# Middle phase with the router's columns stationary, and additions of GpSimd in eight pieces in the last phase

### What is the reference?

```python
# layer 1, on x [8, 512, 256]; E = 8 experts, 8 heads of 64
xn = layernorm(x)
# attention branch
xn1 = layernorm(xn, ln1_g, ln1_b)
pot = xn1 @ w_pot + b_pot                  # 2 columns: V and gamma
gamma = softplus(pot[..., 1]) + 0.1
h = xn + bk_core_diag(pot[..., 0], gamma) @ w_bk + b_bk
qkv = layernorm(h, ln2_g, ln2_b) @ w_qkv + b_qkv       # [256, 3 * 512]
h = h + hebbian_scan(q, k, v, gamma) @ w_out + b_out
h = h + gelu(layernorm(h, ln3_g, ln3_b) @ w_ff1 + b_ff1) @ w_ff2 + b_ff2
# experts
r_in = xn * rsqrt(mean(xn ** 2) + 1e-6) * D ** -0.5 * router_scale
logits = r_in @ router_w                   # 8 columns, top 2 of 8
moe = combine(top_k(softmax(logits), 2), experts(xn))
return x + h + moe
```

### Which lines change?

In the middle phase the ten columns become the stationary side and the turned tokens stream past, 512 at a time; the result, ten partitions by 512 tokens, is copied to SBUF (`lgT`) by ScalarE and turned back by TensorE in four small transposes. This runs one batch behind. In the last phase each addition of GpSimd is done in eight pieces of 128x128 elements, and the splitting of w_qkv starts with the two pieces that the q columns need; those of k and v follow after the first transposes.

```diff
+        def lgt(b):
+            return (lgps, cp)[b % 2][0:E + 2, 1, :]
...
+                def logit_rows(b):
+                    act.wait_ge(lt_done, b + 1)
+                    A(lgT[:, b % 2, :], lgt(b), ACT.Copy).then_inc(lt_ready, 1)
+
                 for b in range(B):
+                    act.wait_ge(tp_ready, b + 1)
+                    if b >= 2:
+                        act.wait_ge(lt_done, b - 1)
+                    A(yT[:, b % 2, :, :], tp[:, b % 2, :, :], ACT.Copy).then_inc(yT_ready, 1)
                     if b >= 2:
                         logits(b - 2)
-                    act.wait_ge(tp_ready, b + 1)
-                    A(yT[:, b % 2, :, :], tp[:, b % 2, :, :], ACT.Copy).then_inc(yT_ready, 1)
+                    if b >= 1:
+                        logit_rows(b - 1)
                 logits(B - 2)
+                logit_rows(B - 1)
                 logits(B - 1)
...
+                def logit_rows(b):
+                    pe.wait_ge(yT_ready, b + 1)
+                    if b >= 2:
+                        pe.wait_ge(lt_ready, b - 1)
+                    for c in range(C):
+                        last = M(lgt(b), proj[:, c, :], yT[:, b % 2, c, :], start=(c == 0), stop=(c == C - 1))
+                    last.then_inc(lt_done, 1)
+
                 def logits(b):
-                    pe.wait_ge(yT_ready, b + 1)
+                    pe.wait_ge(lt_ready, b + 1)
                     if b >= 2:
                         pe.wait_ge(lg_copied, b - 1)
                     for j in range(J):
-                        for c in range(C):
-                            last = M(lgv(b)[:, j, :], yT[:, b % 2, c, j * P:(j + 1) * P], proj[:, c, :], start=(c == 0), stop=(c == C - 1))
+                        last = nc.tensor.transpose(lgv(b)[:, j, :], lgT[:, b % 2, j * P:(j + 1) * P], ident[0:E + 2, 0:E + 2])
                     last.then_inc(lg_done, 1)
...
                     if b + 1 < B:
                         turn(b + 1)
-                    logits(b)
+                    logit_rows(b)
+                    if b >= 1:
+                        logits(b - 1)
+                logits(B - 1)
...
         def piece(i):
-            return i // 3, slice(i % 3 * N, (i % 3 + 1) * N)
+            return i % C, slice(i // C * N, (i // C + 1) * N)
...
                 def add_bout(b):
                     pool.wait_ge(xh2_ready, b + 1)
-                    Q.tensor_tensor(own(b), own(b), mid_dim(bout[:, :], J), ALU.add).then_inc(bout_added, 1)
+                    for t in range(b * J, (b + 1) * J):
+                        for half in halves:
+                            Q.tensor_tensor(y_all[:, t, half], y_all[:, t, half], bout[:, half], ALU.add).then_inc(bout_added, 1)
...
-                        st.link(Q.tensor_tensor(own(b - 1), own(b - 1), mid_dim(bf2[:, :], J), ALU.add))
+                        for j in range(J):
+                            for half in halves:
+                                last = Q.tensor_tensor(y_all[:, (b - 1) * J + j, half], y_all[:, (b - 1) * J + j, half], bf2[:, half], ALU.add)
+                        st.link(last)
                         pool.wait_ge(x_in, 16 * b)
-                        Q.tensor_tensor(own(b - 1), own(b - 1), ost[:, :, :], ALU.add).then_inc(res_ready, 1)
+                        for j in range(J):
+                            for half in halves:
+                                last = Q.tensor_tensor(y_all[:, (b - 1) * J + j, half], y_all[:, (b - 1) * J + j, half], ost[:, j, half], ALU.add)
+                        last.then_inc(res_ready, 1)
...
-                for i in range(PIECES):
-                    c, part = piece(i)
-                    A(Wqh[:, c, part], Wqkv[:, c, part], ACT.Copy).then_inc(qkv_first, 1)
+                def round_weights(first, end):
+                    for i in range(first, end):
+                        c, part = piece(i)
+                        A(Wqh[:, c, part], Wqkv[:, c, part], ACT.Copy).then_inc(qkv_first, 1)
+
+                round_weights(0, C)
                 for kind, n in shares(-1, 0):
                     if (kind, n) == ("qk", 0):
+                        round_weights(C, PIECES)
                         act.wait_ge(qkv_low, PIECES)
...
                     elif kind == "qk":
                         if n == 0:
                             pe.wait_ge(xT2_ready, C * (b + 2))
-                            pe.wait_ge(qkv_low, PIECES)
+                        if b < 0:
+                            pe.wait_ge(qkv_low, C if n < HP else 2 * C)
...
                         if n == 0:
-                            ve.wait_ge(bout_added, b)
+                            ve.wait_ge(bout_added, 2 * J * b)
...
+                low_weights(0, C)
                 for c in range(C):
                     share("t2", -1, c)
+                low_weights(C, PIECES)
```

More of the change, by code:

```diff
@@ L1202, in phase_middle @@
         lgp = lgps[:, 0, :]
+        lgT = rows_area[0:E + 2, :].rearrange("p (k n) -> p k n", k=2)
+        assert GR * P == 2 * N
         def lgv(b):
-            return lgps[:, b % 2, 0:J * (E + 2)].rearrange("p (j e) -> p j e", e=E + 2)
+            return lgps[:, 0, b % 2 * J * (E + 2):(b % 2 + 1) * J * (E + 2)].rearrange("p (j e) -> p j e", e=E + 2)
+        def lgt(b):
+            return (lgps, cp)[b % 2][0:E + 2, 1, :]
         c_ready, w_in, var2_ready, rs2_ready = sem("c3_ready"), G["routing_in"], sem("var2_ready"), sem("rs2_ready")
@@ L1209, in phase_middle @@
         tp_ready, yT_ready, lg_done, lg_copied = sem("tp3_ready"), sem("yT_ready"), sem("lg3_done"), sem("lg3_copied")
+        lt_done, lt_ready = sem("lt_done"), sem("lt_ready")
         proj_ready, sums_done = sem("proj_ready"), sem("sums_done")
@@ L1909, in wait_freed @@
             eng.wait_ge(freed[w % 2], w // 2 + 1)
-        def own(b):
-            return y_all[:, b * J:(b + 1) * J, :]
         with nc.Block() as block:
@@ L1944, in _ @@
                 Q = nc.gpsimd
+                halves = (slice(0, P), slice(P, D))
                 def gather(b):
@@ L2128, in share @@
                     elif kind == "v" or kind == "vl":
+                        if b < 0:
+                            pe.wait_ge(qkv_low, PIECES)
                         for i, (x, wq) in enumerate(((xT2h, Wqh), (xT2l, Wqh), (xT2h, Wql))):
@@ L2284, in _, with low_weights @@
                 ve.sem_inc(xh2_ready, 1)
[L2285 to L2288, removed]
+                def low_weights(first, end):
+                    for i in range(first, end):
+                        c, part = piece(i)
+                        ve.wait_ge(qkv_first, i + 1)
+                        V.tensor_tensor(Wql[:, c, part], Wqkv[:, c, part], Wqh[:, c, part], ALU.subtract).then_inc(qkv_low, 1)
+                low_weights(0, C)
                 for c in range(C):
                     share("t2", -1, c)
+                low_weights(C, PIECES)
                 differences(0)
```

### What did one profiled run look like?

One profiled execution on the slowest core, in us unless ns is written; L12 is line 12 of the kernel. 1 busy time (PEld: TensorE's weight loads), 2 busy tenths in 40 slices (PEclk: granted clock), 3 DMA queues, 4 the chain that ended last, 5 costly groups with the idle time before them and its releaser, 6 DMA issues. The chain is left out here.

```text
span 2147.8 us, 28361 instructions
## 1 busy us (share of the span) xinstructions
PE 1954.3 (91%) x9056; PEld 1149.0 (53%) x9056; DVE 1326.5 (62%) x4014; ACT 787.8 (37%) x1425; POOL 411.5 (19%) x387
## 2 busy tenths in 40 slices
PE   7878999999999999866499999998899999999997
PEld 6734444444444444436255556665456656656656
DVE  6544655646465656673788888873665565565353
ACT  5023444445445444531233333333333333333322
POOL 2120000000000000422422221122231332232121
PEclk9688999999999999975599999999999999999998
DMA  9163232322323231328211111112001010010010
GB/s 311 65 184 104 73 109 64 117 84 95 93 93 109 77 120 31 87 96 313 91 53 45 45 45 45 49 47 65 16 15 35 20 44 25 20 45 20 20 40 30
DMA packets 108496, 163.44 MB, mean 76 GB/s; under 512 B 21304, under 2 KB 69400, under 8 KB 108232
## 3 DMA queue, kind: packets, MB, share of 16 engines
q1 hardware_dynamic: 90040, 114.50, 16.7%
q0 software_dynamic: 14096, 43.01, 6.6%
q10 hardware_dynamic: 4224, 4.19, 0.7%
HBM read 108.14 MB, written 52.97 MB: 75 GB/s over the span
## 5 line engine op out<-in xcount | busy, mean ns | idle before, releaser
L1030 DVE TENSOR_REDUCE nm<-MX 128x2 f32<-128x1024 f32 x256 | 312.8, 1222 | 278.5 <-PE MX L913 278.0
L829 ACT ACTIVATE PT<-EX 128x512 f32<-128x512 f32 x512 | 277.7, 597 | 93.2 <-PE EX L901 90.6
L1673 PE MATMUL gp<-gate,xT 128*128 x568 | 258.5, 598 | 0.7 <-ACT xT L1619 0.6
L2210 DVE TENSOR_TENSOR pm<-S,wd 128x512 f32<-128x512 f32 (+3 forms) x256 | 113.6, 485 | 116.6 <-PE S L2083 116.4
L1673 PEld LDWEIGHTS gp<-gate,xT 128*128 128x128 f32 x568 | 103.5, 192 | 104.8 <-issue 104.8
L901 PEld LDWEIGHTS EX<-Qs,Ks 50*128 50x128 f32 x512 | 48.3, 185 | 180.5 <-issue 88.2
L926 PE MATMUL AV<-PT,V 128*32 128x512 f32 x1024 | 137.6, 609 | 0.8 <-ACT OT L864 0.6
L901 PE MATMUL EX<-Qs,Ks 50*128 50x512 f32 x512 | 129.4, 502 | 9.0 <-ACT PT L829 4.6
L1681 PE MATMUL yp<-lin,hidT 128*128 x568 | 134.5, 380 | 1.8 <-ACT hidT L1636 1.8
L913 PE MATMUL MX<-Ks,Qs 48*128 48x512 f32 x512 | 116.8, 451 | 18.0 <-DVE nm L1030 17.8
L1594 POOL DMA_INDIRECT xt<-scratch_xs,token_of x71 | 71.6, 1009 | 313.5 <-PE txp L1658 309.9
(11 more groups left out here) (395 smaller groups left out, 3438.9 us busy)
## 6 DMA issues: line engine op xcount, KB each, us to landing
W<-in_W POOLq DMA_DIRECT2D x16, 1024.0 KB, 7.1
scratch_parts<-parts SPq DMA_DIRECT2D x32, 512.0 KB, 3.8
Qs<-scratch_parts SPq DMA_DIRECT2D x192, 64.0 KB, 2.2
Ks<-scratch_parts SPq DMA_DIRECT2D x192, 64.0 KB, 2.2
scratch_ys<-ysb SPq DMA_DIRECT2D x71, 128.0 KB, 1.7
gate<-in_gate SPq DMA_DIRECT2D x16, 512.0 KB, 11.9
x_all<-in_x SPq DMA_DIRECT2D x8, 512.0 KB, 8.5
Wt<-in_Wt SPq DMA_DIRECT2D x8, 512.0 KB, 6.2
```

The costliest lines, as they stand in the source:

```text
L829: A(PT[:, t % 2, 2 * p + e, :], EX[:, (4 * t + 2 * p + e) % 3, :], ACT.Exp).then_inc(e_done, 1)
L1030: v.tensor_reduce(nm[:, g % 2, :, s], MX[:, :, :], AX.X, ALU.max, negate=True).then_inc(max_taken, 1)
L1673: mm = M(gp[:, g, :], xT[:, c, :], gate[:, c, ds(e, 1), g * HID:(g + 1) * HID].squeeze(1), start=(c == 0), stop=(c == C - 1))
L2210: V.tensor_tensor(pm[:, t % 2, e, 0:n], S[:, (2 * t + e) % 3, 0:n], weights(b, c), ALU.mult).then_inc(p_ready, 1)
```

### What were the times without the change?

| | |
|---|---|
| median of 3 runs | 2154.94 us (2153.08 to 2154.98) |
| profiled execution, own time and span | 2149.58 us, 2147.8 us |
| busy share PE, PEld, DVE, ACT, POOL | 91%, 53%, 62%, 37%, 19% |
| stretch 976 to 998 us (middle phase) | PE busy 21.94 of 22.00 us, PEld 21.84, DVE 0.00, granted clock 0.50 |
| stretch 1067 to 1075 us (experts) | PE busy 8.00 of 8.00 us, granted clock 1.00 |
| PE on DVE's pm (L2083 <- L2210), 1480 us to the end | 24.4 us in 20 waits, longest 2.5 us |
| GpSimd's 128x256 addition (L1609) | 739 ns, median |
| GpSimd's 128x1024 additions (L1966, L1980, L1982) | 2389, 2370 and 2672 ns, medians |

### What did the forecast say?

The prediction took one chain to bound the kernel, paced by TensorE in the middle phase. Savings of 7.5 + 0.5 + 2.5 = 10.5 us gave 2144.5 us, range 2138 to 2151.

### What happened to the run time?

New time over old: 0.9886, so faster.

| | before | after |
|---|---|---|
| median | 2154.76 us (6 runs, 2153.08 to 2158.27) | 2130.94 us (6 runs, 2124.83 to 2137.81) |
| ratio, 95% interval | | 0.9886 (0.9866 to 0.9906) |
| profiled execution, own time and span | 2149.58 us, 2147.8 us | 2126.69 us, 2124.9 us |

The change is 23.8 us faster, where 10.5 us were forecast. All three parts of the sum pointed the right way, and all three were too small.

What follows compares the result with a forecast made beforehand.

Steps and rivals of the forecast that it cites:

- three parts of the sum: Savings forecast: 7.5 us until the logits are ready, 0.5 us net at the last phase's start, 2.5 us over eight batches.
- The bound of the middle phase: Middle phase: TensorE sets the pace at 5.0 us per batch, VectorE sits 30.5 us, and savings move everything behind.
- The price of a streamed batch: Middle phase at full clock: a batch costs 1.1 + 1.8 + 0.45, some 3.3 us.
- When the clock rises: Middle phase: half clock until about 968 us; two slow batches cost 2 us, six fast give back 10, tail takes 1.
- The start of the last phase: Before the first projection: TensorE's wait ends 1.7 us earlier, the next power is held back 1.2 us; 0.5 us net.
- The short additions: Last phase: GpSimd's smaller pieces let VectorE's subtractions in between; 2.5 us allowed over eight batches.
- GpSimd's longer total still ends before the experts are added: Last phase: GpSimd's additions take 7.5 us for 4.8, yet end before the experts are added.
- The other side: Middle phase: clock stays at half, the phase loses 8 to 9 us, kernel about 2161 us; slower was given 0.10.
- the first term: Middle phase: logits ready 7.5 us earlier, through streamed passes at a clock that rises to full.

### Why was the prediction wrong?

The kernel became 23.8 us faster, not 10.5. Two causes make it: the stretch up to the routing logits is 11.9 us shorter because TensorE's clock is granted in full during most of it (1.00 from 966 to 989 us), and the batches of the last phase, with the end behind them, lose 12.6 us because GpSimd's short additions let VectorE through before TensorE runs out of work. The start of the last phase adds 1.8 us; the first layer and the routing, which the change does not touch, were 3.3 us longer in the trace of after.

- **The bound of the middle phase: right.** The prediction read that TensorE sets the pace, 5.0 us a batch, and that VectorE's 30.5 us of waiting pass every saved microsecond on. With the new middle phase alone the kernel took 2144.79 us, 11.3 us less than the 2156.12 us of the kernel before that was timed beside it.

- **The price of a streamed batch: right.** 3.3 us at full clock was forecast, 3.18 us measured.

- **When the clock rises: the term was mis-sized.** The prediction charged two batches at half clock and a longer tail, and so came to 7.5 us (its own terms, 10 less 2 less 1, make 7); the stage saved 11.9. The clock rose during the first four streamed passes, which took 2.51 us (1.89 us once the clock was full), and none of the eight batches cost more than before. The clock is the cause: the old order with 118 useless columns streamed beside the ten, with as many weight loads as before, also got the clock from 0.50 to 1.00 and took 2140.51 us, 15.6 us less than the 2156.12 us of the kernel before. Before the clock rose TensorE had turned and streamed without a gap for 5.6 us (959.56 to 965.20, at 0.50); in the kernel before, with ten columns a pass, it was busy for 36.94 of 37.00 us (961 to 998) and stayed at 0.50. So the profile's busy share did not foretell the rise. What the clock goes by was not shown further than this: it rose with 512 and with 128 columns a pass, and not with ten.

- **The start of the last phase: right in direction, too small.** It was to give 0.5 us net and gave 1.8. Two pieces of the weight splitting ahead of the first projection saved 1.9 us (1.7 forecast). The later first power took 0.6 us of it (1.2 forecast); another 0.5 us came back behind it.

- **The short additions: the term failed.** The prediction saw that VectorE's subtractions wait beside GpSimd, read one pair at 2.27 us where 1.38 are needed (the xT2l subtractions, of the same size, take 0.692 us each, L2215), and allowed 2.5 us in all; the batches lost 14.6. That pair was the first of the program, and it met only one of GpSimd's additions. In five of the eight batches the pair met two and took 3.97 us, and TensorE waited 2.48 us behind it. With the additions whole again in the changed kernel the time rose by 11.9 us to 2142.88 us. The step left out a second price: after that wait TensorE's clock falls to 0.50 and is back only some microseconds later (0.74, 0.50 and 0.91 in the three stretches of 2 us behind it). In one batch the same wait of 2.48 us left the clock at 1.00, and the quarter of the batch that holds the wait took 13.67 us; in the next four the clock fell, its mean was 0.89, and that quarter took 15.2 us. So of the 3.7 us that each of those four saved, 2.2 are the wait and 1.5 the clock. The kernel with the dead columns gives the same price: 13.65 us where the clock stayed, 15.15 to 15.17 in the three batches behind it, where it fell; in the one ahead of it, where it fell too, 14.4 us, and 22.04 us for 21.30 in the next quarter. So does the same quarter of the last batch, which has a wait of 2.33 us in the kernel before and in the changed kernel with four pieces: 13.90 us with a fall, 12.62 without.

- **What VectorE waits for: shown by size.** Beside additions of 128, 256 and 1024 columns the pair of subtractions took 1.83, 2.08 and 3.97 us in five batches. In the other three it took 1.58 to 1.72, 2.23 to 2.38 and 2.24 to 2.37 us: there a single addition of 1024 columns was running, and pieces of 256 gained nothing. The subtractions have both inputs in SBUF. VectorE's pair of 128-column products, with one input in PSUM, took 0.47 us in the midst of GpSimd's additions in the changed kernel, and the same 0.47 us with GpSimd idle in the kernel before. The pair that ended 0.56 us after the second long addition, and the three sizes, agree with a subtraction that waits for the end of the addition that is running; what the two engines share there was not shown.

- **"GpSimd's longer total still ends before the experts are added": wrong.** An addition of 128x128 took 0.455 us (0.47 estimated), eight pieces 3.4 to 4.3 us instead of 2.4 to 2.7, and since VectorE arrived earlier than before, it waited 1.36 us for the residual. That cost 1.04 us in each of five batches and 2.0 us at the end of the program, where VectorE waited 2.42 us. With four pieces instead of eight these costs vanished (the quarter behind it took 21.3 us for 22.33, the end 49.21 us for 51.21), and the last phase from the end of its first pair of heads on was 4.5 us shorter than with eight, 595.6 us for 600.1; the medians, 2128.58 and 2130.94 us, are too close to the spread to show it.

- **The other side, a clock that stays low in the middle phase and 2161 us, did not come.** It was the right thing to fear: the first term hung on the clock.

What stays open: why layer 0, the same code in all these kernels, ends anywhere from 955.3 to 964.7 us; and why the same wait of TensorE brings its clock down in most batches and not in all. No change was made to take the fall away while keeping the wait: its 1.3 to 1.5 us are read from batches, in four traces, with the same wait and the clock at either level behind it. The new order of the weight splitting was not run by itself; its 1.9 us are read from the stretch in front of the first projection.

### What carries over to other kernels?

Look at the granted clock beside the busy share: here a stage of ten-column matmuls had TensorE busy for 21.94 of 22.00 us at a granted clock of 0.50, and streaming 128 columns, most of them useless, was the cheaper program, 2.66 us a batch for 5.0. It was cheaper than the rewritten order too, 28.29 us for 31.00. Cut GpSimd's long SBUF instructions where VectorE has short work with two SBUF inputs on TensorE's path (here 3.97 us beside pieces of 1024 columns, 1.83 beside 128), but only as fine as the fixed cost allows (0.455 us for 128 columns, 0.73 for 256): four pieces were enough here in most batches, and eight made the residual late. Price a wait of TensorE with the clock that it may lose behind it (here 1.5 us behind 2.48 us of waiting), and read it in every batch: here VectorE's first pair of subtractions took 2.27 us and the next five 3.97.

### What did the runs show of the hardware that was not expected?

- Streaming 128 columns a pass instead of 10 behind the same weight loads made a batch faster, 2.66 us for 5.0, because the granted clock went from 0.50 to 1.00.
- A wait of TensorE of 2.3 to 2.5 us brought the clock to 0.50 for part of the next 4 us in five of the six batches of the kernel before that have it; in the first of them the clock stayed at 1.00. With the middle phase alone it fell in all six, with the dead columns in all but the second, and with four pieces the one such wait left the clock at 1.00.
- GpSimd's fp32 additions of 128x128, 128x256 and 128x1024 took 0.455, 0.73 and 2.37 to 2.67 us (medians), and beside them VectorE's pair of 128x512 subtractions took 1.83, 2.08 and 3.97 us in the batches where additions followed one another.
